# VectorE builds the one-hots and the mask of the routing; low parts of the expert weights in another order

## The diff under test

VectorE makes the float copy of the two indices, the two one-hots and the mask itself, in `choose`, right behind the search for the indices; the mask waits there until GpSimd has added the previous mask to the running counts. GpSimd keeps that addition and the copy of the first index into the row, which moves to `prepare_row`. Behind the loop, GpSimd's order becomes additions, rows and scatters alone. Of VectorE's low parts of weights, two (the last of W1, the first of W2) move from ahead of the last tile's `slots` to behind the tables; two of W2 move behind the first expert tile's `fx_low`.

```diff
@@ -989,13 +989,26 @@
                 k = j % 2
                 dve.wait_ge(logits_ps, t + 1)
 
-                if not (isinstance(t, int) and t < 2):
-                    dve.wait_ge(hot_ready, t - 1)
                 apart(dve)
                 V.max(top[:, k], ps_r[:, D:D + E]).then_inc(top_chain, 1)
                 dve.wait_ge(top_chain, t + 1)
                 apart(dve)
                 V.max_index(top_i[:, k], top[:, k], ps_r[:, D:D + E]).then_inc(top_ready, 1)
+                dve.wait_ge(top_ready, t + 1)
+                if not (isinstance(t, int) and t < 2):
+                    dve.wait_ge(row_ready, t - 1)
+                apart(dve)
+                V.tensor_copy(top_f[:, k], top_i[:, k, 0:2]).then_inc(hot_chain, 1)
+                dve.wait_ge(hot_chain, 2 * t + 1)
+                apart(dve)
+                for c in range(2):
+                    ins = V.tensor_scalar(hot[:, k, c], iota_e[:], top_f[:, k, c:c + 1], None, ALU.is_equal)
+                ins.then_inc(hot_chain, 1)
+                dve.wait_ge(hot_chain, 2 * t + 2)
+                if not (isinstance(t, int) and t == 0):
+                    dve.wait_ge(cum_ready, t)
+                apart(dve)
+                V.tensor_tensor(mask[:], hot[:, k, 0], hot[:, k, 1], ALU.add).then_inc(hot_ready, 1)
 
             def slots(t, j):
 
@@ -1149,9 +1162,7 @@
                 weights_low(w1_lo, w1_hi, w1_hi_done, w1_done, e, e)
             dve.wait_ge(x2t_sb, NT)
             choose(NT - 1, TB - 1)
-            for e in (E - 2, E - 1):
-                weights_low(w1_lo, w1_hi, w1_hi_done, w1_done, e, e)
-            weights_low(w2_lo, w2_hi, w2_hi_done, w2_done, 0, W2_ORDER[0])
+            weights_low(w1_lo, w1_hi, w1_hi_done, w1_done, E - 2, E - 2)
             slots(NT - 1, TB - 1)
 
 
@@ -1229,9 +1240,12 @@
                 weights_low(w2_lo, w2_hi, w2_hi_done, w2_done, i, W2_ORDER[i])
 
 
-            for i in (1, 2, 3):
+            weights_low(w1_lo, w1_hi, w1_hi_done, w1_done, E - 1, E - 1)
+            for i in (0, 1):
                 w2_low(i)
             fx_low(0, 0)
+            for i in (2, 3):
+                w2_low(i)
 
             V.tensor_reduce(tmpf[:, 1, :], past_tiles[:], AX.X, ALU.add)
             link(V.tensor_scalar(tmpf[:, 0, :], tmpf[:, 0, :], float(E), float(FT), ALU.is_ge, ALU.mult))
@@ -1338,25 +1352,6 @@
                     pool.wait_ge(x2_ready, t - 1)
                 G.tensor_tensor(rstd2[:, k, 1:2], rstd2[:, k, 0:1], half_neg[:, 0:1], ALU.pow).then_inc(rstd2_ready, 1)
 
-            def one_hots(t, j):
-
-                k = j % 2
-                pool.wait_ge(top_ready, t + 1)
-                if not (isinstance(t, int) and t == 0):
-                    add_choices(t - 1)
-                if not (isinstance(t, int) and t < 2):
-                    pool.wait_ge(slots_ready, t - 1)
-                apart(pool)
-                G.tensor_copy(top_f[:, k], top_i[:, k, 0:2]).then_inc(hot_chain, 1)
-                pool.wait_ge(hot_chain, 3 * t + 1)
-                apart(pool)
-                G.tensor_copy(rows[:, j, C_E1:C_E1 + 1], top_f[:, k, 0:1])
-                for c in range(2):
-                    G.tensor_scalar(hot[:, k, c], iota_e[:], top_f[:, k, c:c + 1], None, ALU.is_equal
-                                    ).then_inc(hot_chain, 1)
-                pool.wait_ge(hot_chain, 3 * t + 3)
-                G.tensor_tensor(mask[:], hot[:, k, 0], hot[:, k, 1], ALU.add).then_inc(hot_ready, 1)
-
             def add_choices(t):
                 pool.wait_ge(rank_ps, t + 1)
                 pool.wait_ge(hot_ready, t + 1)
@@ -1367,6 +1362,7 @@
                 k = j % 2
                 pool.wait_ge(slots_ready, t + 1)
                 apart(pool)
+                G.tensor_copy(rows[:, j, C_E1:C_E1 + 1], top_f[:, k, 0:1])
                 G.tensor_tensor(rows[:, j, C_G2:C_G2 + 1], ex[:, k:k + 1], den[:, 1 + k:2 + k], ALU.mult
                                 ).then_inc(row_chain, 1)
                 G.tensor_copy(slot_i[:, j], slot_f[:, k])
@@ -1391,8 +1387,8 @@
                     t1, j1 = routed(qb, j, 1)
                     t3, j3 = routed(qb, j, 3)
                     t4, j4 = routed(qb, j, 4)
-                    if t3 is not None:
-                        one_hots(t3, j3)
+                    if t3 is not None and not (isinstance(t3, int) and t3 == 0):
+                        add_choices(t3 - 1)
                     if t1 is not None:
                         x1_rsqrt(t1, j1)
                     if t4 is not None:
@@ -1402,14 +1398,14 @@
             over_blocks(pool, body)
 
 
-            one_hots(NT - 3, 1)
+            add_choices(NT - 4)
             prepare_row(NT - 4, 0)
             scatter(NT - 4, 0)
-            one_hots(NT - 2, 2)
+            add_choices(NT - 3)
             x1_rsqrt(NT - 1, 3)
             prepare_row(NT - 3, 1)
+            add_choices(NT - 2)
             scatter(NT - 3, 1)
-            one_hots(NT - 1, 3)
             for t in (NT - 2, NT - 1):
                 prepare_row(t, t % TB)
                 scatter(t, t % TB)
```

## The program it belongs to

```python
def attention(x):                       # x: (1, 4096, 256), float32
    Q, K, V = x @ Wq.T, x @ Wk.T, x @ Wv.T
    scores = where(causal, Q @ K.T / 16, -inf)
    return softmax(scores) @ V @ Wo.T

def ffn(x):                             # 8 experts, hidden width 512
    top_vals, top_idx = top_k(softmax(x @ Wg), 2)
    top_vals = top_vals / sum(top_vals)
    onehot = one_hot(top_idx, 8)
    mask, score = sum(onehot, axis=2), sum(onehot * top_vals[..., None], axis=2)
    y_e = relu((x * mask_e) @ W1[e] + b1[e]) @ W2[e] + b2[e]
    return sum over e of y_e * score_e

x = x + attention(layernorm(x))
x = x + ffn(layernorm(x))
```

## The kernel as it stood

| what | before |
|---|---|
| time, median of 3 runs (lowest to highest) | 880.22 us (878.37 to 882.95) |
| time of the profiled execution | 882.87 us |
| its span in the profile | 881.1 us |
| mean granted TensorE clock | 0.965 |
| TensorE (PE) busy | 808.1 us, 92% |
| VectorE (DVE) busy | 542.5 us, 62% |
| ScalarE (ACT) busy | 353.5 us, 40% |
| GpSimd (POOL) busy | 285.0 us, 32% |
| chain that ended last, by engine | PE 84%, issue 4%, DMA 3%, DVE 3%, POOL 3%, ACT 2% |
| one-hots on GpSimd (L1355) | 64 instructions, 19.3 us, 310 ns each |
| mask on GpSimd (L1358) | 32 instructions, 7.3 us, 229 ns each |
| copy of the indices on GpSimd (L1350) | 32 instructions, 7.7 us, 242 ns each |

### Profiler output for the unedited kernel

How to read it: one execution, slowest core, us unless ns; L and a number is a source line. 1 busy time by engine, 2 the same in 40 slices (tenths; PEclk the granted TensorE clock), 3 DMA queues, 4 the chain that set the end, 5 groups by cost and what they waited for, 6 DMA issues and landing times.

```text
span 881.1 us, 23220 instructions
## 1 busy us (share of the span) xinstructions
PE 808.1 (92%) x5496; PEld 733.1 (83%) x5497; DVE 542.5 (62%) x1771; ACT 353.5 (40%) x908; POOL 285.0 (32%) x552
## 2 busy tenths in 40 slices
PE   5689999999999999999999999744999999999991
PEld 4578889998999999989999999643998999899891
DVE  4466666756765656556655555578666666666660
ACT  2233344444444444444444444661334333433430
POOL 3024443432322222222201122271344444444442
PEclk9899999999999999999999999975999999999996
DMA  4122221211111011101101000863344444444442
GB/s 155 43 79 97 70 88 65 68 65 48 60 60 48 24 48 48 48 24 48 48 6 66 25 24 25 306 225 116 51 78 73 77 78 72 75 81 72 75 62 27
DMA packets 55521, 62.70 MB, mean 71 GB/s; under 512 B 5920, under 2 KB 50976, under 8 KB 55104
## 3 DMA queue, kind: packets, MB, share of 16 engines
q1 hardware_dynamic: 40864, 43.17, 15.8%
q0 software_dynamic: 13504, 18.10, 11.9%
q10 hardware_dynamic: 1120, 1.06, 0.4%
HBM read 30.56 MB, written 23.35 MB: 61 GB/s over the span
## 4 chain that ended last, share of the span: by engine, by line
PE 84%; issue 4%; DMA 3%; DVE 3%; POOL 3%; ACT 2%; POOLq 0%; ACTq 0%; DVEq 0%; SPq 0%
PE ps L384 67%; PE ps L458 7%; PE ps L634 4%; DMA out<-y_sb,xf 2%; PE ps L610 2%; PE ps L495 1%; PE ps L487 1%; PE ps L413 1%; ACT probs L707 1%; PE ps L502 1%; DVE pt_lo L869 1%; POOL xg_rows L1383 1%; ACT pt_hi L715 1%; DMA s_sb<-in_L_attn_Wk 1%; POOL hot L1355 1%
## 5 line engine op out<-in xcount | busy, mean ns | idle before, releaser
L1427 POOL DMA_INDIRECT out<-y_sb,xf x72 | 111.9, 1554 | 164.7 <-ACT y_sb L839 117.7
L869 DVE TENSOR_TENSOR pt_lo<-ps,pt_hi 128x256 fp32r<-128x256 f32 (+1 forms) x272 | 101.3, 411 | 96.8 <-ACT pt_hi L715 95.5
L384 PE MATMUL ps<-v_hi,pt_hi 128*128 (+1 forms) x528 | 151.9, 288 | 8.4 <-DVE pt_lo L869 7.7
L384 PE MATMUL ps<-v_hi,pt_lo 128*128 (+1 forms) x528 | 149.6, 283 | 0.0
L384 PE MATMUL ps<-v_lo,pt_hi 128*128 (+1 forms) x528 | 149.1, 282 | 0.0
L715 ACT CAST pt_hi<-ps 128x256 fp32r<-128x256 f32 (+1 forms) x144 | 52.8, 366 | 201.5 <-PE ps L458 201.5
L932 DVE TENSOR_SCALAR_CACHE_REDUCE s_sb<-ps,run_max 128x512 f32 (+1 forms) x112 | 84.1, 751 | 67.5 <-PE ps L384 67.5
L384 PE MATMUL ps<-xt_hi,q_hi 128*128 (+4 forms) x288 | 121.1, 420 | 0.3 <-DVE q_lo L869 0.2
L384 PEld LDWEIGHTS ps<-v_hi,pt_hi 128*128 128x128 f32 x528 | 100.6, 191 | 19.6 <-issue 10.5
L384 PE MATMUL ps<-xt_hi,q_lo 128*128 (+4 forms) x288 | 110.8, 385 | 0.0
L384 PE MATMUL ps<-xt_lo,q_hi 128*128 (+4 forms) x288 | 110.3, 383 | 0.0
(11 more groups left out here) (162 smaller groups left out, 1791.2 us busy)
## 6 DMA issues: line engine op xcount, KB each, us to landing
xf<-xg_rows SPq DMA_DIRECT2D x72, 130.0 KB, 2.4
w_lo<-in_L_ffn_W SPq DMA_DIRECT2D x16, 512.0 KB, 9.4
x_res<-in_L_attn_in_features SPq DMA_DIRECT2D x32, 128.0 KB, 2.1
xt_hi<-xs_hi SPq DMA_DIRECT2D x16, 256.0 KB, 2.5
xt_lo<-xs_lo SPq DMA_DIRECT2D x16, 256.0 KB, 2.5
out<-x SPq DMA_DIRECT2D x32, 128.0 KB, 1.7
x_in<-in_L_attn_in_features SPq DMA_DIRECT2D x14, 256.0 KB, 2.9
b_sb<-in_L_ffn_b SPq DMA_DIRECT2D x3, 1024.0 KB, 12.7
```

Of the source, the lines that this page charges most:

```text
L384: ins = nc.tensor.matmul(dst, a, b, start=start and k == 0, stop=stop and k == n - 1, skip_group_check=not check)
L869: return V.tensor_tensor(dst, src, high.bitcast(F32), ALU.subtract)
L1427: G.indirect_dma_start(out=out, out_offset=bass.IndirectOffsetOnAxis(ap=xf[:, u, C_TOK:C_TOK + 1].bitcast(U32), axis=0), in_=y_sb[:, u], i ...
```

## Forecast, written ahead of the run

TensorE was taken to bound the attention, GpSimd's last scatters and then VectorE's queue the passage. +4.5 in the loop, +1 in early blocks and -1 in the passage, less overlaps, gave about +3 us: 883 us, 876 to 890 in 8 of 10 cases.

## Timing with the edit

Run time went up by 4.2%.

| | before | after |
|---|---|---|
| median (lowest to highest) | 880.41 us (878.37 to 882.95) | 916.76 us (915.28 to 919.86) |
| ratio, 95% interval | | 1.0416 (1.0377 to 1.0455) |
| span of the profiled execution | 881.1 us | 918.1 us |
| last tile's attention output starts | 581.20 us | 615.25 us |
| from there to the end | 299.9 us | 302.9 us |

Of the 37.0 us between the two profiled executions, 34.05 lie ahead of the last tile's attention output and 2.95 behind it. The passage to the experts, where the new order of the weights lies, is not where the time went.

A forecast was written before the change was run, and what follows sets the result against it.

The forecast's parts named there:

- What bounds the kernel: TensorE bounds the attention; the passage to the experts hangs on GpSimd's last scatters, then on VectorE's queue.
- The chain and its slack: Attention loop: four small VectorE operations add 0.9 us a tile, about 0.65 us slack; 4 to 5 us over some 20 tiles.
- The first two query blocks: Short turns: a tile may lose 0.5 us, but TensorE's ranking stops waiting for GpSimd's one-hots; 0 to 2 us counted.
- The passage: To the experts: scatters 3.8 us sooner, less about 0.7 us of routing and two low parts of 1.20 us each; -1.
- The sum: Whole kernel: +4.5 in the loop, +1 in early blocks, -1 in the passage, less a little for overlaps: about +3 us.
- The other side that was named, 874 us: Added operations fit the slack, early tiles gain about 1 us each, passage keeps 3.8 us; faster by over 0.5%: 0.22.

## Afterwards

### Why the prediction missed

**The main cause.** The kernel became 36 us slower, 916.76 us instead of 880.41, because the change put four small operations, each waiting for the one before, into VectorE's program order in front of what TensorE waits for. A copy of that chain with results that nobody reads, added to the kernel before with VectorE's loop over query blocks 3 to 6 written out straight, made the attention 19.7 us longer (903.62 us in all, ratio 1.0255). The second cause is the growth of VectorE's program, whose loop now stands still at each of its three jumps back. With that loop written out straight the changed kernel took 907.68 us, and its attention lost 23.9 us instead of 34.05, so 10.1 us go with the jumps. Storing constants to a scratch tile in the kernel before, as many instructions as the change adds in the loop and ahead of it, brought the same three stalls of 2.5 to 2.7 us and 11.7 us in the three turns behind them (889.89 us in all, ratio 1.0092). 19.7 and 10.1 are 29.8 of the 34.05 us that the attention lost. The rest, some 4 us, was not taken apart.

- *What bounds the kernel.* That TensorE bounds the attention and that VectorE's order stands close behind was right, and most of the loss follows from how close.
- *The chain and its slack: 0.9 us a tile against 0.65 us of slack, so 0.2 to 0.25 us reach TensorE, 4 to 5 us in all.* The mechanism was right and so, nearly, was the delay; the slack was mis-sized. The slots came 1.13 us later behind the search for the indices: a dependent step takes about 0.28 us from start to start (0.30 and 0.28 us, and 0.50 for the two one-hots together), with operations of 0.17 us. The low parts of the probabilities behind them came 0.74 us later in the tile from which the slack had been read, and 0.83 to 1.07 us in the other turns of query blocks 3 to 7. The slack was 0.36 us there and 0.42 to 0.45 us in the other turns: TensorE's need was read from VectorE's next instruction, which starts at 483.84, but TensorE's product started at 483.64, and from the start of the low parts to such a product it takes 0.56 us and not the 0.4 us of the first low part alone. So 0.4 to 0.6 us reached TensorE. The copied chain cost 0.2 to 0.8 us a turn in blocks 3 to 7, in most of them 0.4 to 0.5, and 9.3 us in these 20 turns together. A difference of two close numbers doubles with a small error in one of them.
- *The first two query blocks: 0 to 2 us.* Measured +6.8 us, and 2.0 us more in the third. VectorE's chain there leads without slack to the next softmax and the normalised rows, for which TensorE waited 7.0 us in block 1, before 0.7. Of the gain that was to be set against it, TensorE's rank no longer waiting for GpSimd (4.2 us in four places), 2.9 us in three places came back as waits of the rank for VectorE. And TensorE's clock was lower: in block 1 the granted clock had been 1.00 in two of four turns and was 0.84 to 0.88 in all four afterwards, with TensorE idle for 0.5 to 0.8 us more in each. This second price was in no term, and it was not measured apart.
- *The term that was missing.* Nothing in the sum said that VectorE's loop itself could become too long. The profile of before could not show it as a wait, but it did show 20 packets on the instruction queue. The Trainium skill, "Runtime: NRT & Kernel Launch", section "Instruction fetch mechanics", says that an engine holds a window of two pages of its program, and that a taken branch to a target outside the window waits for a fetch. The trace agrees: 2.5 to 2.7 us without a semaphore at each jump back, and 15 more packets for three jumps. It differs in size: the Trainium skill speaks there of blocks of 16 KiB, the packets on this queue have 8,192 bytes, and the measurement decides (the profile's other instruction queue has 13 packets of 16 KiB). Behind a stall of 2.6 us TensorE ran at its lower level, 1.2 GHz (0.50 granted from 229 to 234 us), and each jump cost its turn 3.4 to 4.7 us in the kernel with the stores. Whether the change's 32 more instructions in a pass or its 56 or so ahead of the loop (another place in the program) are what counts was not tried apart; the stores did both.
- *The passage: -1 us, with 3.8 us gained at the scatters, 0.7 lost in the last tile and 2.4 lost to the low parts of weights.* It became +1.6 us for the last tile and +2.95 us behind its attention output. Of the 3.8 us, 1.0 was left at the last scatter, mainly since two small operations of GpSimd ran into VectorE's low parts and took 1.19 and 1.17 us instead of 0.18. The two low parts behind the first expert's rows cost what was said, 4.4 us growing to 6.6. TensorE reached the first transposes of hidden rows 0.9 us later. In the 14.7 us behind that its granted clock was 0.69, a mix of its two levels, 1.2 and 2.4 GHz, where it had been 0.86 (TensorE had been busy for 7.9 of the 30.0 us ahead of this stretch, before for 8.1 of 29.2); by these rows I estimate another 2.5 us (0.17 of 14.7 us). But putting the old order of weights back alone gave no time (919.22 us, ratio 1.0435 against 1.0416) and 0.5 us in the trace.
- *The sum.* The three terms, +4.5, +1 and -1, are 4.5 us, of which 1.5 were taken off for overlaps without a row that shows any.
- *The other side that was named, 874 us,* lay in the wrong direction: the added operations did not fit the slack.

### What to carry to other kernels

Price a chain of small dependent operations by the starts of such a chain in the trace (here about 0.28 us a step), not by their lengths, and set it against the slack of whatever stands behind it in the same engine's order; read that slack at the start of the instruction that waits for it on the other engine, not at what VectorE does next. An engine that is 62% busy can still have only 0.4 us of room at the place where the work goes in. Moving work off an engine that waits for others (GpSimd, 32% busy) to one that others wait for gains nothing unless the old engine was what ended the waits. And before adding instructions to a long loop, look at the instruction queue: if it grows by packets in every pass, the loop is fetched anew, and code written out straight may be the quicker one (907.68 us against 916.76 here).

### What the runs showed of the hardware

- A loop of VectorE that stayed quiet on the instruction queue for some 290 us was fetched in each pass, five packets of 8,192 bytes, once it had some 32 instructions more in a pass and stood some 56 later in the program. Each jump back then cost 2.5 to 2.7 us, and 3.4 to 4.7 us in the turn's time. The same work written out straight was fetched as well (26 packets in all instead of 35) and showed no such stall.
- Empty instructions without a wait are not in the trace and cost nothing (881.94 us against 882.37); 16 stores of one column take 0.28 us together.
- Operations of one column on GpSimd, 0.18 us by themselves, took 1.17 to 1.23 us while VectorE subtracted 128x1024 elements from SBUF to SBUF, in both kernels. What the two share was not tried.
